# Second batch's features loaded by halves, and W_base products that wait for half a tile, in an adaLN transformer block

## Chip, cores, metric

One core of a Trainium2 chip. The metric is the device time of one execution in microseconds; less is better.

## The reference

Two batches of 1024 tokens with 1024 features go through one block. Six modulation vectors per batch (sa, ca, ga, sb, cb, gb) come from `silu(c) @ wmod`; ga and gb are kept at least 0.25 from zero.

```
h = layernorm(x) * (1 + ca) + sa
x = x + ga * attention(h, wq, wk, wv, wo)      # rotary, causal, 32 heads of 32 features
h = layernorm(x) * (1 + cb) + sb
x = x + gb * (h @ W_base.T + b_base + moe(h))  # 8 experts of rank 16, gated by softmax and a threshold
```

Everything is float32 in and out.

## The kernel before

Each float32 operand of a matmul is held as a rounded part (`_hi`) and a residual (`_lo`), and each product is made three times (hi x hi, hi x lo, lo x hi).

**The attention part** runs over 32 units `u` (two heads of one batch), each of 12 slots `i`: a slot is a tile of the transposed scores, with its exponentials (ScalarE) and its products with the values two slots later. Into PE's stream between them go the row maxima of the next unit (`row`) and pieces of the projections of later heads (`chain(t, n, ...)`, `t` = four heads of one batch, `t` = 0 to 7 for the first batch and 8 to 15 for the second; `n` = 0 to 5: q and k of the first 512 tokens, q and k of the others, v of both). A chain is 24 products, 3 per group `kt` of 128 features, and is cut into four slots of six. It reads the features of the batch from `hT_hi` and `hT_lo` (128 partitions x 8 groups x 1024 tokens).

These two tiles hold the first batch's features until the last products of `t` = 7 have read them: chain (7, 4) for columns `c` = 0, in slots 8 to 11 of unit 12, and chain (7, 5) for `c` = 1, in slots 0 to 3 of unit 13. The second batch's features have been written to `h_scratch` by then, and `load_next_hT(c)` (line 1070 on SP for `hT_lo`, line 1562 on ScalarE for `hT_hi`) brings 512 columns in two DMAs of 1 MB, one per half of the groups. It waits for `proj_mm`, which counts finished chains. The first reader is chain (8, 0), in slots 4 to 7 of unit 13 (line 1245 waits for each half).

The order on each queue is written by hand: on SP the load of `c` = 0 stands in unit 13 behind `stack` (six DMAs that put `rot` into `stk`, for unit 14) and `place_m` (two small DMAs of the maxima, `m_rows`, into `stk`); on ScalarE behind the exponentials of slot 0.

**The second part** runs over 16 tiles `i` of 128 tokens. `phase_b_tensor` makes the products with W_base (line 701) and with the small matrix of experts and gates (line 703), then the transposes of the next tile's normed features (`turn_xn`), the expert products, and the projection with wo of the tile after the next (`project`, only while there is one). The features of a tile come in two halves: DVE modulates (line 810), ScalarE rounds (line 736, `h2_hi_ok`), GpSimd takes the residual (line 904, `h2_lo_ok`). The products of tile `i` wait for both halves, for `ag_cp` (the gates' bank has been copied), and for `y_ev`, which DVE raises when it has read the output bank `ps_s[0]` of the tile before (line 867).

Of the kernel before, what the change touches and what calls it, by code (L numbers as in the profile page):

```python
# [5 lines left out]
F32 = mybir.dt.float32  # L6
# [8 lines left out]
P = 128  # L15
# [3 lines left out]
G = H // GH  # L19
NT = S // P  # L20
KT = D // P
BANK = 512
# [21 lines left out]
NU = len(TILES)  # L44
# [167 lines left out]
def adaln_block(nc, x_in, wq, wk, wv, wo, W_base, b_base, W_gate, W_thr, b_thr, A_w, B_w, c_in, wmod,  # L212
# [3 lines left out]
    h_dram = nc.dram_tensor("h_scratch", [2, D, S], F32, kind="Internal").ap()  # L216
# [6 lines left out]
    with outer:  # L223
        def sem(name):
            return outer.enter_context(nc.semaphore(name))
# [46 lines left out]
        hT_hi = sb("hT_hi", [P, KT, S], F32R)  # L272
# [145 lines left out]
        v_lo_ok = sem("v_lo_ok")  # L418

        proj_mm = sem("proj_mm")  # L420
        rope_mul = sem("rope_mul")
        rope_sin_ok = sem("rope_sin_ok")
        rope_add = sem("rope_add")
# [265 lines left out]
        def phase_b_tensor(pe):  # L689
            def body(hp, e, b, bj, has_next, has_next2):  # L690
                i = tile_of(hp, e)
                pe.wait_ge(h2_hi_ok, 2 * i + 2)
                pe.wait_ge(h2_lo_ok, 2 * i + 2)
                pe.wait_ge(ag_cp, i + 1)
                pe.wait_ge(y_ev, i + 1)
                for c in range(0, D, BANK):
                    for kt in range(KT):
                        hi, lo, cols = h2_hi[:, kt, :], h2_lo[:, kt, :], slice(c, c + BANK)
                        passes = [(hi, wb_hi, ag_hi), (hi, wb_lo, ag_lo), (lo, wb_hi, ag_hi)]
                        for n, (h, w, a) in enumerate(passes):  # L700
                            pe.matmul(ps_s[0][:, cols], h, w[:, kt, cols], start=(kt == 0 and n == 0), stop=False)  # L701
                            if c == 0:
                                mm = pe.matmul(ps_s[1][:, 0:AGW], h, a[:, kt, :], start=(kt == 0 and n == 0),
                                               stop=(kt == KT - 1 and n == 2))
                    if c == 0:
                        mm.then_inc(ag_ok, 1)
                pe.wait_ge(hw_ok, i + 2)
                pe.wait_ge(hwT_lo_ok, i + 1)
                pe.transpose(ps_pv[:, 0:P], hw[:, :, :].rearrange("p e r -> p (e r)"), ident[:, :]).then_inc(hwT_ok, 1)
                if has_next:  # L710
                    turn_xn(pe, i + 1)
                pe.wait_ge(hwT_hi_ok, i + 1)
                pe.wait_ge(hwT_lo_ok, i + 2)
                for c in range(0, D, BANK):
                    mm = three(pe, ps_s[0][:, c:c + BANK], hwT_hi[:, :], hwT_lo[:, :], bt_hi[:, c:c + BANK],
                               bt_lo[:, c:c + BANK], False, True)
                mm.then_inc(y_ok, 1)
                if has_next2:
                    project(pe, i + 2)

            for part in range(2):
                turn_weights(pe, part)
            pe.wait_ge(st_hi, UNITS)
            pe.wait_ge(st_lo, UNITS)
            tile_loops(pe, body)

        def split_a(act, i):
# [231 lines left out]
        def _(sp):  # L959
# [17 lines left out]
            def load_next(tt):  # L977

                n = NT + tt
                if tt:  # L980
                    sp.wait_ge(ln_tr, 2 * n)
                else:
                    sp.wait_ge(mod_sum, MODC)
                sp.dma_start(x_next[:, :], x_rows[n * P:(n + 1) * P, :]).then_inc(ln_x[tt % 2], 16)
# [82 lines left out]
            sp.wait_ge(mod_mm, MODC)  # L1067
            stack(1, 0)

            def load_next_hT(c):  # L1070

                sp.wait_ge(h_st, 2 * 16 * 2 * NT)
                sp.wait_ge(proj_mm, 6 * G - 1 + c)
                for half in range(2):
                    sp.dma_start(hT_lo[:, 4 * half:4 * half + 4, c * BANK:(c + 1) * BANK].bitcast(F32), h_dram[1].rearrange(
                        "(k p) t -> p k t", p=P)[:, 4 * half:4 * half + 4, c * BANK:(c + 1) * BANK]).then_inc(hT_ld[c][half], 16)

            def load_wo(k):
                sp.dma_start(wo_raw[k], wo[k * P:(k + 1) * P, :]).then_inc(wo_ld[k], 16)
# [6 lines left out]
            for u in range(PAIRS):  # L1086
                t, p = u // 2, u % 2
                if u + 1 < PAIRS:
                    sp.wait_ge(st_ok, NS * u)
                    stack(u + 1, 1)  # L1090
                if u == PAIRS - 1:
                    sp.wait_ge(sum_ok, NW * PAIRS)
                    for e in range(2):
                        load_x1(sp, e, e)
                place_m(u, 1)
                if u == 2 * G - 3:
                    load_next_hT(0)
                if p and t + 2 < T:
                    load_w(2, t + 2)
                if 0 <= u - 1 - LN_U < NT:  # L1100
                    store_next(u - 1 - LN_U, 1)
                if u:
                    store_attn(2 * u - 1)
                if u == PAIRS - 4:
                    sp.wait_ge(ln_tr, 4 * NT)
                    for k in range(2):
                        load_wo(k)
                if u == PAIRS - 2:
                    load_early(sp)
                    load_ga(sp)  # L1110
                if u == PAIRS - 1:
                    for n in range(len(stage), len(stage) + 3):
                        load_piece(sp, n)
                if p and t + 3 < T:
                    load_w(0, t + 3)
                if u + 1 < PAIRS:
                    place_m(u + 1, 0)
                if u == 2 * G - 3:
                    load_next_hT(1)
                if u == PAIRS - 3:  # L1120
                    sp.wait_ge(rope_mul, 4 * T)
                    load_a(sp, 0)
                if u == PAIRS - 4:
                    sp.wait_ge(v_hi_ok, 2 * T)
                    sp.wait_ge(v_lo_ok, 2 * T)
                    for k in range(2, 4):
                        load_wo(k)
                if u + 2 < PAIRS:
                    sp.wait_ge(st_ok, NS * u + BANKS_OF[7][-1] + 1)
                    stack(u + 2, 0)  # L1130
                if 0 <= u - LN_U < NT:
                    store_next(u - LN_U, 0)
                if not p and t + 2 < T:
                    load_w(1, t + 2)
                if u == PAIRS - 4:
                    sp.wait_ge(proj_mm, 6 * (T - 1) + 4)
                    for k in range(4, KT):
                        load_wo(k)
                store_attn(2 * u)
                if u == PAIRS - 1:  # L1140
                    for n in range(len(stage) + 3, 2 * len(stage)):
                        load_piece(sp, n)
                if 0 <= u + 1 - LN_U < NT:
                    load_next(u + 1 - LN_U)
                if u == PAIRS - 2:
                    sp.wait_ge(a_lo_ok, 1)
                    load_a(sp, 1)
# [5 lines left out]
        def _(pe):  # L1153
# [69 lines left out]
            def chain(t, n, m0, m1):  # L1223
# [18 lines left out]
                for m in range(m0, m1):  # L1242
                    kt, way = m // 3, m % 3
                    if b and way == 0 and kt % 4 == 0:
                        pe.wait_ge(hT_ld[c][kt // 4], 32)
                    if t == 0 and n in (0, 2) and way == 0:
                        pe.wait_ge(ln_hi, KT * c + kt + 1)
                        if kt % 2:
                            pe.wait_ge(ln_lo, KT // 2 * c + kt // 2 + 1)
                        else:  # L1250
                            pe.wait_ge(ln_lo_even, KT // 2 * c + kt // 2 + 1)
                    w = (w_hi, w_hi, w_lo)[way]
                    h = (hT_hi, hT_lo, hT_hi)[way]
                    mm = pe.matmul(q_bank[(6 * t + n) % 2], w[:, j, kt, :], h[:, kt, cols], start=(m == 0), stop=(m == 3 * KT - 1))  # L1254
                if m1 == 3 * KT:
                    mm.then_inc(proj_mm, 1)

# [166 lines left out]
        def _(act):  # L1424
# [134 lines left out]
                    chunk_stored(act, x - 2)  # L1559
                act.copy(attn_sb[:, x % 2, :], ps_pv[:, 0:BANK // 2]).then_inc(at_ok, 1)  # L1560

            def load_next_hT(c):

                act.wait_ge(h_st, 2 * 16 * 2 * NT)
                act.wait_ge(proj_mm, 6 * G - 1 + c)
                for half in range(2):
                    act.dma_start(hT_hi[:, 4 * half:4 * half + 4, c * BANK:(c + 1) * BANK].bitcast(F32), h_dram[0].rearrange(
                        "(k p) t -> p k t", p=P)[:, 4 * half:4 * half + 4, c * BANK:(c + 1) * BANK]).then_inc(hT_ld[c][half], 16)

            for k in range(FIRST_MOD):  # L1570
                ln_out(2 * k)
# [47 lines left out]
            for u in range(PAIRS):  # L1619
                t, p = u // 2, u % 2  # L1620
                for i in range(NU):
# [10 lines left out]
                        copy_v(*V_AT[u, i])  # L1632
                    row_exps(u + 1, i)
                    softmax_exp(u, i)
                    if u == 2 * G - 3 and i in (0, 4):
                        load_next_hT(i // 4)
                    if (u, i) in VT_AT:
                        copy_vT(*VT_AT[u, i])
                    if i == L1_SLOT:
# [414 lines left out]
```

## Time and profile before

| what | us |
|---|---|
| three runs: median (lowest, highest) | 1658.51 (1657.69, 1659.34) |
| the profiled execution | 1659.32 |
| its span | 1657.4 |
| PE busy | 1584.3 |
| ScalarE busy | 1030.0 |
| DVE busy | 965.7 |
| GpSimd busy | 615.6 |

The attention part takes the time up to about 1220 us, the 16 tiles the rest. PE is busy nearly everywhere, so the places to look at are those where it is not. A timeline row gives an instruction's start and length, engine, line, operation, what it writes and reads, and in brackets how long its engine stood before it and what ended that.

### The profile page before, as it was taken

To read this page: it belongs to the slowest core of one execution; us is meant where nothing else is said; L and a number is where in the kernel's file an instruction comes from. 1 tells how busy PE (TensorE), PEld (TensorE's weight loads), DVE (VectorE), ACT (ScalarE), POOL (GpSimd) and SP (SyncE) were. 2 spreads that over 40 slices of the span, in tenths; PEclk is the share of its full clock that TensorE was granted. 3 is DMA by queue.
4 is the path that set the end of the run, shared out by engine and by line. 5 is a ranking of instruction groups with operands and counts; after the bars stand their busy time and mean duration, and the time that the engine had idled before them with its cause. 6 is when DMAs were issued, how large, how long until landed. Compare 5 with 4: busy or idle time off the path is not lost.

```text
span 1657.4 us, 29434 instructions
## 1 busy us (share of the span) xinstructions
PE 1584.3 (96%) x9530; PEld 1179.2 (71%) x9530; DVE 965.7 (58%) x2932; ACT 1030.0 (62%) x2662; POOL 615.6 (37%) x485
## 2 busy tenths in 40 slices
PE   4899999999999999999999999998989999999996
PEld 3556767667677767777777777775668888888885
DVE  5627577676765746666657566665654545454533
ACT  2347888989889878898898898988520101010100
POOL 3633253443533424234234243237014343433332
PEclk9999999999999999999999999997989999999998
DMA  9673444445443383243323332354431111111110
GB/s 349 225 257 83 110 101 115 117 111 138 126 113 77 88 274 93 60 102 73 83 73 86 97 75 61 91 168 112 101 103 51 63 54 60 64 52 66 48 63 26
DMA packets 172034, 174.43 MB, mean 105 GB/s; under 512 B 21044, under 2 KB 120676, under 8 KB 171896
## 3 DMA queue, kind: packets, MB, share of 16 engines
q1 hardware_dynamic: 169784, 168.54, 36.4%
q10 hardware_dynamic: 2112, 4.19, 0.8%
q8 instruction: 68, 1.11, 0.3%
q14 instruction: 70, 0.57, 0.1%
HBM read 96.65 MB, written 25.18 MB: 74 GB/s over the span
## 4 chain that ended last, share of the span: by engine, by line
PE 70%; DVE 8%; DMA 6%; POOL 6%; issue 6%; ACT 4%; SPq 1%; DVEq 0%; ACTq 0%; POOLq 0%
PE ps_s L1254 14%; PE ps_qkv L1254 13%; PE ps_s L1296 9%; PE ps_pv L1323 9%; PE ps_t L1265 8%; PE ps_s L701 5%; PE ps_qkv L673 3%; PE ps_s L673 3%; DMA x<-in_L_attn_x_dram 2%; POOL h_lo L904 1%; DMA x_start<-in_L_attn_x_dram 1%; DMA out_dram<-x 1%; POOL x L919 1%; DVE rows_sb L1776 1%; POOL xn L917 1%
## 5 line engine op out<-in xcount | busy, mean ns | idle before, releaser
L1516 ACT ACTIVATE rows_sb<-rows_sb,bias_m 128x640 f32<-128x640 f32 (+7 forms) x512 | 396.1, 774 | 12.5
L1776 DVE CUSTOM_DVE_ANT_0 rows_sb<-ps_t,mask 128x512 f32<-128x512 f32 (+3 forms) x512 | 296.8, 586 | 166.8 <-PE ps_t L1265 158.3
L1552 ACT ACTIVATE probsT<-ps_s 128x512 f32<-128x512 f32 (+2 forms) x640 | 321.2, 542 | 41.3 <-PE ps_s L1296 23.5
L1265 PE MATMUL ps_t<-stk 96*128 96x512 f32 (+3 forms) x768 | 269.8, 354 | 9.4 <-DVE smax L1776 7.3
L1296 PE MATMUL ps_s<-stk 98*128 98x512 f32 (+3 forms) x768 | 228.1, 378 | 1.9 <-ACT probsT L1552 1.2
L1802 DVE TENSOR_TENSOR ps_s<-ps_s,mask_t 128x128 f32<-128x128 f32 (+1 forms) x384 | 120.4, 340 | 170.9 <-PE ps_s L1296 167.2
L1296 PEld LDWEIGHTS ps_s<-stk 98*128 98x128 f32 x768 | 128.9, 191 | 84.9 <-issue 52.4
L1265 PEld LDWEIGHTS ps_t<-stk 96*128 96x128 f32 x768 | 147.1, 192 | 58.4 <-DVE smax L1776 12.4
L1937 POOL TENSOR_TENSOR rope_b<-rope_b,rope_sin 128x512 f32<-128x512 f32 x64 | 82.7, 1293 | 281.8 <-DVE rope_b L1761 281.8
L1323 PE MATMUL ps_pv<-probsT,v_all 128*32 128x256 f32 (+1 forms) x2816 | 181.8, 352 | 0.0
L1254 PE MATMUL ps_qkv<-hT_hi,w_hi 128*128 128x512 f32 x384 | 158.9, 414 | 7.9 <-DVE hT_lo L1736 4.0
L1776 DVE CUSTOM_DVE_ANT_0 rows_sb<-ps_t,mask,smax_part 128x128 f32<-128x128 f32 (+3 forms) x256 | 140.8, 550 | 41.9 <-PE ps_t L1265 13.0
L1913 POOL TENSOR_TENSOR w_lo<-w_raw,w_hi 128x512 fp32r<-128x512 f32 x64 | 83.9, 1313 | 213.7 <-ACT w_hi L1464 213.7
L746 ACT ACTIVATE gsm<-ag_out,bthr 128x1 f32<-128x1 f32 x16 | 4.7, 295 | 249.5 <-DVE ag_out L833 249.5
L1254 PE MATMUL ps_s<-hT_hi,w_hi 128*128 128x512 f32 x384 | 155.9, 406 | 1.6 <-DVE rope_b L1761 1.5
L1254 PE MATMUL ps_qkv<-hT_lo,w_hi 128*128 128x512 f32 x384 | 153.3, 399 | 0.0
L1254 PE MATMUL ps_qkv<-hT_hi,w_lo 128*128 128x512 f32 x384 | 153.0, 398 | 0.0
L1254 PE MATMUL ps_s<-hT_lo,w_hi 128*128 128x512 f32 x384 | 151.2, 394 | 0.0
L1254 PE MATMUL ps_s<-hT_hi,w_lo 128*128 128x512 f32 x384 | 151.1, 393 | 0.0
L1323 PEld LDWEIGHTS ps_pv<-probsT,v_all 128*32 128x32 f32 x2816 | 78.2, 110 | 86.7 <-issue 49.4
L1945 POOL TENSOR_TENSOR rot<-rope_b,rot 128x512 fp32r<-128x512 f32 x64 | 84.4, 1318 | 85.3 <-ACT rot L1486 85.3
L701 PE MATMUL ps_s<-wb_hi,h_hi 128*128 128x512 f32 x256 | 108.7, 424 | 7.2 <-POOL h_lo L904 5.1
(213 smaller groups left out, 3049.9 us busy)
## 6 DMA issues: line engine op xcount, KB each, us to landing
stk<-rot SPq DMA_DIRECT2D x384, 128.0 KB, 2.4
probsT<-in_L_wmod_dram SPq DMA_DIRECT2D x5, 2048.0 KB, 10.6
wm_one<-in_L_wmod_dram SPq DMA_DIRECT2D x5, 2048.0 KB, 14.3
w_raw<-in_L_attn_wq_dram SPq DMA_DIRECT2D x16, 512.0 KB, 4.1
w_raw<-in_L_attn_wk_dram SPq DMA_DIRECT2D x16, 512.0 KB, 4.8
w_raw<-in_L_attn_wv_dram SPq DMA_DIRECT2D x16, 512.0 KB, 4.1
attn_scratch<-attn_sb SPq DMA_DIRECT2D x128, 64.0 KB, 2.8
h_scratch<-h_pair SPq DMA_DIRECT2D x32, 256.0 KB, 2.9
```

The source lines that it names most:

```text
L673: mm = pe.matmul(q_bank[c], (a_hi, a_hi, a_lo)[way][:, kt, :], (wo_hi, wo_lo, wo_hi)[way][:, kt, c * BANK:(c + 1) * BANK], start=m % (3 * ...
L701: pe.matmul(ps_s[0][:, cols], h, w[:, kt, cols], start=(kt == 0 and n == 0), stop=False)
L1254: mm = pe.matmul(q_bank[(6 * t + n) % 2], w[:, j, kt, :], h[:, kt, cols], start=(m == 0), stop=(m == 3 * KT - 1))
L1265: pe.matmul(bank[:, 0:c1 - c0], stk[0:3 * HD, u % 2, 0, qt // 4, h, qt % 4 * P:(qt % 4 + 1) * P], stk[0:3 * HD, u % 2, 1, part, h, 0:c1 - ...
L1296: mm = pe.matmul(s_bank[w % 3][:, a * n:(a + 1) * n], stk[0:3 * HD + 2, u % 2, 1, kt // 4, h, kt % 4 * P:(kt % 4 + 1) * P], stk[0:3 * HD + ...
L1323: mm = pe.matmul(ps_pv[to:to + HD, first // 2 * P:BANK // 2], v_all[:, t % 2, kt, at:at + HD], tiles[:, first - at0:4 - at0:2, :], start=k ...
L1516: act.activation(row, row, ACT.Exp, bias=bias_m[:, qt, h:h + 1], scale=SCALE, accum_out=sums[:, qt // 4, h, qt % 4:qt % 4 + 1]).then_inc(s ...
L1552: act.activation(probsT[:, w % 4, hs[0]:hs[-1] + 1, 0:n], s_bank[(NS * u + k) % 3][:, 0:len(hs) * n].rearrange("p (h n) -> p h n", h=len(hs)),
L1776: dve.tensor_tensor_reduce(rows_sb[:, to, at + c0:at + c1], bank[:, 0:n], mask[:, BANK - n:BANK] if last else mask[:, 0:1].broadcast_to([P ...
L1802: dve.tensor_tensor(part, part, mask_t[:, :].unsqueeze(1).broadcast_to([P, len(hs), P]), ALU.add).then_inc(tri_ok, 1)
L1913: pool.tensor_tensor(w_lo[:, j, ks, :].rearrange("p k (h e m) -> p (k h) e m", h=GH, e=2), w_raw[:, (3 * t + j) % 2, ks, :].rearrange("p k ...
L1945: pool.tensor_tensor(rot[:, j, 1, cols].bitcast(F32R), rope_b[:, :], rot[:, j, 0, cols], ALU.subtract).then_inc(rot_lo, 1)
```

## The change

`load_next_hT` loads one half of the groups per call. The first half waits for a new semaphore, `half_mm`, which PE raises when the twelfth product of chain (7, 4), and of chain (7, 5), is done; the second half waits for `proj_mm` as before. For `c` = 0 the first half's calls move up: on SP to the end of unit 12, on ScalarE behind the exponentials of slot 10 of unit 12. For `c` = 1 both halves stay where they were. In `phase_b_tensor` the wait for the features of a tile becomes a wait for the first half ahead of group 0 and one for the second half ahead of group 4.

```diff
         def phase_b_tensor(pe):
             def body(hp, e, b, bj, has_next, has_next2):
                 i = tile_of(hp, e)
-                pe.wait_ge(h2_hi_ok, 2 * i + 2)
-                pe.wait_ge(h2_lo_ok, 2 * i + 2)
                 pe.wait_ge(ag_cp, i + 1)
                 pe.wait_ge(y_ev, i + 1)
                 for c in range(0, D, BANK):
                     for kt in range(KT):
+                        if c == 0 and kt % 4 == 0:
+                            pe.wait_ge(h2_hi_ok, 2 * i + kt // 4 + 1)
+                            pe.wait_ge(h2_lo_ok, 2 * i + kt // 4 + 1)
...
-            def load_next_hT(c):
+            def load_next_hT(c, half):
 
                 sp.wait_ge(h_st, 2 * 16 * 2 * NT)
-                sp.wait_ge(proj_mm, 6 * G - 1 + c)
-                for half in range(2):
-                    sp.dma_start(hT_lo[:, 4 * half:4 * half + 4, c * BANK:(c + 1) * BANK].bitcast(F32), h_dram[1].rearrange(
-                        "(k p) t -> p k t", p=P)[:, 4 * half:4 * half + 4, c * BANK:(c + 1) * BANK]).then_inc(hT_ld[c][half], 16)
+                if half:
+                    sp.wait_ge(proj_mm, 6 * G - 1 + c)
+                else:
+                    sp.wait_ge(half_mm, c + 1)
+                sp.dma_start(hT_lo[:, 4 * half:4 * half + 4, c * BANK:(c + 1) * BANK].bitcast(F32), h_dram[1].rearrange(
+                    "(k p) t -> p k t", p=P)[:, 4 * half:4 * half + 4, c * BANK:(c + 1) * BANK]).then_inc(hT_ld[c][half], 16)
...
+                    if t == G - 1 and n >= 4 and m == 3 * KT // 2 - 1:
+                        mm.then_inc(half_mm, 1)
```

ScalarE's `load_next_hT` changes in the same way.

On SP, from the end of unit 12 to the load in unit 13, before and then with the change (`attn_scratch` is the store of unit 12, `stk<-rot` the stack for unit 14, `stk<-m_rows` the maxima of unit 13):

```order
L1033 DMA attn_scratch<-attn_sb 64x2x128
L1015 DMA stk<-rot 32x2x512 [waits rot_lo,st_ok]
L1015 DMA stk<-rot 32x2x512 x5
L1022 DMA stk<-m_rows 1x8x128 [waits m_ok]
L1022 DMA stk<-m_rows 1x8x128
L1075 DMA hT_lo<-h_scratch 128x4x512 [waits proj_mm,h_st]
L1075 DMA hT_lo<-h_scratch 128x4x512
```

```order
L1036 DMA attn_scratch<-attn_sb 64x2x128
L1080 DMA hT_lo<-h_scratch 128x4x512 [waits half_mm,h_st]
L1018 DMA stk<-rot 32x2x512 [waits rot_lo,st_ok]
L1018 DMA stk<-rot 32x2x512 x5
L1025 DMA stk<-m_rows 1x8x128 [waits m_ok]
L1025 DMA stk<-m_rows 1x8x128
L1080 DMA hT_lo<-h_scratch 128x4x512 [waits proj_mm,h_st]
```

The first of the two loads now stands ahead of the stack and the maxima; the second stays.

On ScalarE, from the exponentials of slot 10 of unit 12 to those of slot 0 of unit 13, before and then with the change:

```order
L1552 ACTIVATE probsT<-ps_s0 128x2x256 [waits pv_ok,tri_ok,st_ok]
L1486 CAST rot<-rope_b 128x512 [waits stacked1_1,stacked0_1,rope_add]
L1464 CAST w_hi<-w_raw 128x512 [waits proj_mm,w_ld0]
...
L1552 ACTIVATE probsT<-ps_s0 128x512 [waits pv_ok,tri_ok,st_ok]
L1567 DMA hT_hi<-h_scratch 128x4x512 [waits proj_mm,h_st]
L1567 DMA hT_hi<-h_scratch 128x4x512
```

```order
L1562 ACTIVATE probsT<-ps_s0 128x2x256 [waits pv_ok,tri_ok,st_ok]
L1579 DMA hT_hi<-h_scratch 128x4x512 [waits half_mm,h_st]
L1496 CAST rot<-rope_b 128x512 [waits stacked1_1,stacked0_1,rope_add]
L1474 CAST w_hi<-w_raw 128x512 [waits proj_mm,w_ld0]
...
L1562 ACTIVATE probsT<-ps_s0 128x512 [waits pv_ok,tri_ok,st_ok]
L1579 DMA hT_hi<-h_scratch 128x4x512 [waits proj_mm,h_st]
```

The first load moved ahead of the rounding of `rot` and of the weights; no other instruction of ScalarE moved.

## Rows read from the trace of the kernel before

**Rows 1.** Windows: stretch, length, busy per engine (instructions), PEclk, DMA share, GB/s.
```profile
580.00:585.00 5.00, 5.00 (x36) 3.54 (x35) 2.20 (x10) 4.49 (x12) 3.26 (x3) 1.00 0.22 47
...
595.00:600.00 5.00, 2.33 (x8) 1.60 (x7) 0.70 (x2) 2.66 (x8) 0.00 (x0) 0.81 1.05 381
...
620.00:660.00 40.00, 40.00 (x260) 29.52 (x260) 25.25 (x90) 35.42 (x96) 17.90 (x14) 1.00 0.36 85
```

**Rows 2.** What PE waited for: total us, times, longest.
```profile
PE ps_s L701 <- POOL h_lo L904: 5.1, 1, 5.1
...
PE ps_qkv L1254 <- DMA hT_lo<-h_scratch: 2.7, 1, 2.7
```

**Rows 3.** Timeline of PE, unit 13, slots 4 and 5.
```profile
594.70 0.72 PE L1296 MATMUL ps_s<-stk 98*128 98x512 f32 x2 [0.66 <-DMA stk<-m_rows]
...
598.33 0.76 PE L1254 MATMUL ps_qkv<-hT_hi,w_hi 128*128 128x512 f32 x1 [2.67 <-DMA hT_lo<-h_scratch]
...
602.00 0.74 PE L1296 MATMUL ps_s<-stk 98*128 98x512 f32 x2
```

**Rows 4.** Timeline of PE, unit 15, the same scores.
```profile
664.42 0.63 PE L1296 MATMUL ps_s<-stk 98*128 98x512 f32 x2
...
667.29 0.73 PE L1296 MATMUL ps_s<-stk 98*128 98x512 f32 x2
```

**Rows 5.** Timeline of PE, slot 2's scores in units 12, 14 and 16.
```profile
556.00 0.40 PE L1296 MATMUL ps_s<-stk 98*128 98x256 f32 x2
...
626.54 0.40 PE L1296 MATMUL ps_s<-stk 98*128 98x256 f32 x2
...
691.92 0.40 PE L1296 MATMUL ps_s<-stk 98*128 98x256 f32 x2
```

**Rows 6.** Timeline of SP's DMA issues, units 12 and 13.
```profile
575.99 1.37 SPq L1033 DMA_DIRECT2D attn_scratch<-attn_sb  x2
582.53 4.87 SPq L1015 DMA_DIRECT2D stk<-rot  x6
...
588.98 0.98 SPq L1075 DMA_DIRECT2D hT_lo<-h_scratch  x2
```

**Rows 7.** Timeline of ScalarE and its DMA issues (ACTq), units 12 and 13.
```profile
580.02 0.58 ACT L1552 ACTIVATE probsT<-ps_s 128x512 f32<-128x512 f32 x1
...
584.31 0.40 ACTq L1567 DMA_DIRECT2D hT_hi<-h_scratch  x1
...
602.12 0.37 ACT L1560 COPY attn_sb<-ps_pv 128x256 f32<-128x256 f32 x1 [4.32 <-PE ps_pv L1323]
```

**Rows 8.** Timeline of PE, unit 12: the twelfth product of chain (7, 4).
```profile
578.06 0.39 PE L1254 MATMUL ps_qkv<-hT_hi,w_lo 128*128 128x512 f32 x1
```

**Rows 9.** DMA queues in 586 to 588 us: packets, MB, share of 16 engines.
```profile
q10 hardware_dynamic: 259, 0.53, 83.9%
q1 hardware_dynamic: 8, 0.00, 0.2%
```

**Rows 10.** The tile hT_lo: landing times of its four loads.
```profile
DMA to landing us min/median/max: 5.1/8.7/11.9
```

**Rows 11.** Timeline of all engines, tiles 14 and 15.
```profile
1625.83 0.39 PE L662 MATMUL ps_s<-bt_hi,hwT_lo 128*128 128x512 f32 x1
...
1629.14 1.22 DVE L867 TENSOR_TENSOR xn<-ps_s,bias 128x1024 f32<-128x1024 f32 x1
...
1629.96 1.26 POOL L904 TENSOR_TENSOR h_lo<-h2t,h_hi 128x512 fp32r<-128x512 f32 x1 [2.23 <-ACT h_hi L736]
...
1631.32 0.77 PE L701 MATMUL ps_s<-wb_hi,h_hi 128*128 128x512 f32 x1 [5.10 <-POOL h_lo L904]
```

**Rows 12.** Timeline of PE and its weight loads (PEld), start of tile 2.
```profile
1281.37 0.40 PE L673 MATMUL ps_s<-wo_hi,a_lo 128*128 128x512 f32 x1
1281.37 0.19 PEld L701 LDWEIGHTS ps_s<-wb_hi,h_hi 128*128 128x128 f32 x1
1281.60 0.40 PE L701 MATMUL ps_s<-wb_hi,h_hi 128*128 128x512 f32 x1
```

More of the change, by code:

```diff
@@ L420, in adaln_block @@
         proj_mm = sem("proj_mm")
+        half_mm = sem("half_mm")
         rope_mul = sem("rope_mul")
@@ L1096, in _ @@
                 if u == 2 * G - 3:
-                    load_next_hT(0)
+                    load_next_hT(0, 1)
                 if p and t + 2 < T:
@@ L1118, in _ @@
                 if u == 2 * G - 3:
-                    load_next_hT(1)
+                    for half in range(2):
+                        load_next_hT(1, half)
                 if u == PAIRS - 3:
@@ L1144, in _ @@
                     load_next(u + 1 - LN_U)
+                if u == 2 * G - 4:
+                    load_next_hT(0, 0)
                 if u == PAIRS - 2:
@@ L1560, in pv_out, with load_next_hT @@
                 act.copy(attn_sb[:, x % 2, :], ps_pv[:, 0:BANK // 2]).then_inc(at_ok, 1)
-            def load_next_hT(c):
+            def load_next_hT(c, half):
                 act.wait_ge(h_st, 2 * 16 * 2 * NT)
[L1565 to L1568, printed above, removed]
+                if half:
+                    act.wait_ge(proj_mm, 6 * G - 1 + c)
+                else:
+                    act.wait_ge(half_mm, c + 1)
+                act.dma_start(hT_hi[:, 4 * half:4 * half + 4, c * BANK:(c + 1) * BANK].bitcast(F32), h_dram[0].rearrange(
+                    "(k p) t -> p k t", p=P)[:, 4 * half:4 * half + 4, c * BANK:(c + 1) * BANK]).then_inc(hT_ld[c][half], 16)
             for k in range(FIRST_MOD):
@@ L1634, in _ @@
                     softmax_exp(u, i)
-                    if u == 2 * G - 3 and i in (0, 4):
-                        load_next_hT(i // 4)
+                    if (u, i) == (2 * G - 4, NU - 2):
+                        load_next_hT(0, 0)
+                    if (u, i) == (2 * G - 3, 0):
+                        load_next_hT(0, 1)
+                    if (u, i) == (2 * G - 3, 4):
+                        for half in range(2):
+                            load_next_hT(1, half)
                     if (u, i) in VT_AT:
```

## The prediction

> **What bounds the kernel now.** I read the windows first. In an ordinary stretch of the attention part (620 to 660 us) PE is busy 40.00 of 40 us at the full clock, with ScalarE next at 35.42 [rows 1]: time that PE loses there nobody gives back, and time that PE is given arrives at the end. The change adds no work and removes none, so it can only win where PE stands still. Next the list of what PE waited for. Two entries belong to the edits: 5.1 us, once, for the residual of the second layer's features (h_lo), and 2.7 us, once, for a DMA that brings hT_lo [rows 2]. "Once" matters: the products with W_base run in 16 tiles, and 15 of them show no such wait. Then the timeline of PE around both places [rows 3, 11], of SP and ScalarE around the first [rows 6, 7], and the queues of the DMA engines there [rows 9].
>
> **Edit 1, the load of the second batch.** What the place costs now: in unit 13, slot 4, PE stands 0.66 us before the scores (it waits for the m rows in stk), runs one row product, stands 2.67 us until hT_lo lands, and reaches the next slot's scores at 602.00 [rows 3]. The same stretch one projection step later, from scores to scores, takes 667.29 - 664.42 = 2.87 us [rows 4]; here it took 602.00 - 594.70 = 7.30 us. The clean measure is the period. The same 98x256 scores come at 556.00, 626.54 and 691.92 [rows 5]: 70.54 us with the stall, 65.38 us without. The whole stall is worth 5.16 us: 0.66 for the m rows, 2.67 for hT_lo, and 1.83 that remain. For those I blame the clock, since the windows give 0.81 of full speed in 595 to 600 us, right after PE stood, and the product after the wait took 0.76 us against 0.39 in a quiet stretch [rows 1, 3, 8]; a mean of 0.81 is part the full 2.4 GHz, part the lower level of 1.2.
>
> Does the edit remove it? The product after which the first half is free (the 12th of chain (7,4)) starts at 578.06 and takes 0.39 [rows 8], so half_mm is up at about 578.5. SP finished its store at 575.99 + 1.37 = 577.36 and has nothing until the stack of 582.53 [rows 6], so it issues hT_lo's first half at about 578.5, not behind the stack and the m rows at 588.98: 10 us earlier. ScalarE meets the new place after the exponentials of slot 10, 580.02 + 0.58 = 580.6 [rows 7]; half_mm has been up for 2 us, so it does not wait, and what is queued behind it (rounding rot, splitting W, the row exponentials) moves by one issue of 0.40 us, which leaves 584.31 in exchange [rows 7]. The second half goes where both went. The load of the other columns (c = 1) keeps its places, after both of its semaphores are met. Net cost on SP, ScalarE and PE: nothing, covered by SP's 5 idle us and ScalarE's exchange.
>
> The DMA engines have room: in 580 to 585 us they are 0.22 busy, some 3.9 us of all of them free; saturated, in 595 to 600, they move 381 GB/s [rows 1]. The 2 MB that go early need 2.1 MB / 381 GB/s = 5.5 us, so some 70% fits ahead of the crowd, and all that follows lands about 4 us earlier. The first halves are in by about 587, 8 us before PE asks. The m rows, which now land at 594.70 behind the stack and 2 MB of ScalarE's queue, should be in by about 592 with PE asking at about 594.0, so I count their 0.66 as gone too. The second half of hT_lo still starts at 588.98; PE wants it two slots after 594.0, at 594.0 + 2 x 2.87 = 599.7. The four hT_lo loads took 5.1 to 11.9 us, median 8.7 [rows 10]: 597.7 by the median, 600.9 at worst. **Term: -5.16 us.** From the other side, at least 1.3 us of wait if the worst landing repeats, or 0.66 if the m rows stay late.
>
> **Edit 2, the wait for half a tile.** In tiles 0 to 13 the features are ready long before PE comes (the list has a single wait), tile 0 waits for W_base, and tile 14's features are covered by the projection with wo. Only tile 15 has no such cover. There PE ends the previous tile's work at 1625.83 + 0.39 and starts at 1631.32, when the second residual (1629.96 + 1.26 = 1631.22) is done [rows 11]. It is tempting to count back to the first half's residual, 3.5 us earlier. But the first W_base product also waits for y_ev: DVE must have read ps_s of tile 14 (line 867), and that runs from 1629.14 to 1630.36 [rows 11], behind both modulations on DVE's queue. So **what is late next** is y_ev, and the start moves from 1631.32 to about 1630.47. The second half's residual is in at 1631.22, before the 13th of the W_base products. PE still stands 4.2 us, so the slow clock after it stays. **Term: -0.85 us**, or about half of it, -0.43, if the clock comes back at the same moment and the time won is worked at half speed.
>
> The price: each of the 16 tiles gets one more instruction with waits in mid-tile, in the loops a register instruction too. Such a start of a tile, with four waits, shows no gap: 1281.37 to 1281.60 to the next, 0.23 us, the ordinary pace [rows 12]. I take 0. If a wait hindered the weight load, its 0.19 us would lie bare 16 times: 3.0 us [rows 12].
>
> **Sum.** 5.16 + 0.85 = 6.0 us. The profiled execution took 1659.32 us (span 1657.4 and 1.9 around it) and would take 1653.3. It is 0.8 above the median of the runs, 1658.51, so the median becomes **1652.5 us**.
>
> **Rivals.** (a) *The m rows stay late.* The 0.66 us remain, the rest goes: 1653.2. For it: they are behind the stack on SP's queue, which now also carries 1 MB of hT_lo. (b) *The wait moves to slot 6*, to hT_lo's second half: 1.3 us, with a slow stretch after it up to 1.3 + 1.83 = 3.1: 1653.8 to 1655.6. Against it: the median landing. (c) *The extra waits cost PE*, up to 3.0 us: 1655.5. Against it: the gapless starts. (d) *ScalarE takes over.* It stood 4.32 us during the stall [rows 7], and this rest it loses; if half of it were needed, PE gets 5.16 - 2.16 = 3.0 of the stall back, 1654.7; if all, 0.84, 1656.8. Against it: at 35.42 of 40 it gains back 1 us in 9. (e) *Slower.* SP's queue now has 1 MB ahead of the stack, while ScalarE's queue has work from 582 on. In 586 to 588 us ScalarE's queue (q10) had 83.9% of the engines and SP's (q1) 0.2%, though the stack was still on its way [rows 9]. If hT_lo and the stack starve so, the row product of slot 4 waits for the stack. With the 1.83 us that follow such a wait it decides once the stack lands later than 594.6 + 6.0 - 1.83 = 598.8, 11.4 us after its last issue (582.53 + 4.87 = 587.4 [rows 6]); hT_lo's longest landing was 11.9 [rows 10]. At 14 us PE would stand from 594.6 to 601.4, 6.8 us and the 1.83 after it, 2.6 more than was won: 1661.1. Against it: q1 is alone on empty engines from 578.5 to 582, when most of the 1 MB moves.
>
> On (e) the Trainium skill has a rule: "DMA: Bandwidth & Descriptors", section "Queues, rings and completion order", says that each DMA engine goes round the queues it has work for, a packet from each in turn. By that rule SP's queue would have about half of the engines beside ScalarE's, and (e) could not happen; the stretch above shows 0.2% against 83.9%, so I leave (e) a chance.
>
> **Chances.** Forecast 0.65, (a) 0.10, (b) 0.06, (c) 0.07, (d) 0.06, (e) 0.06. A measurement of this kernel can tell about 0.2%, 3.3 us, from no change: faster means below 1655.2. The forecast, (a), most of (b), and half of (c) and of (d) lie there, and of the forecast's own chance I move 0.08 to "same", since its main term is one stall in one execution: 0.78. Same 0.16, slower 0.06. The forecast's own range is 1651.0 to 1654.0, with the 0.8 us by which runs differ; (a), (b) and most of (c) and (d) reach to 1656: **1650.8 to 1656.0**.
>
> **What would show it.** Edit 1 is right if PE's list of waits has no hT_lo and no m rows, the period across unit 13 is about 65.4 us, and the clock stays at 1.00 there; SP's first hT_lo issue lies near 578.5. It is wrong if PE waits in slot 4 or 6 for stk or hT_lo, or if ScalarE's exponentials appear as PE's releaser there. Edit 2 is right if tile 15 starts about 0.1 us after line 867 ends, with about 4.2 us of PE standing, released by DVE, not POOL; it is wrong if it gives 3.5 us, or if the starts of tiles or their middles show gaps. Phase ends that hang on a clock of their own, which I see none of, would make the sum wrong.

## The result, and the profile after

The change takes the kernel from 1659.09 us (median of 8 runs, 1657.08 to 1661.38) to 1653.24 us (8 runs, 1651.61 to 1655.95). The ratio, 0.9968 with a 95% interval of 0.9957 to 0.9979, means 5.3 us less, between 3.5 and 7.1. The profiled execution took 1654.56 us with a span of 1652.6, 4.8 less than before.

What PE waited for (answers to [rows 2]):

```profile
PE ps_s L704 <- DVE xn L870: 4.2, 1, 4.2
...
PE ps_t L1275 <- DMA stk<-rot: 1.0, 1, 1.0
```

The DMA of hT_lo and the m rows are gone from the list; the wait of 5.1 us for GpSimd is one of 4.2 us for DVE. A wait of 1.0 us is new: for the stack, which is not on the list of before. One more line grew, from 1.2 to 3.0 us, at a place that no edit touches: `PE ps_pv L712 <- DVE hw`, at the end of tile 0 (see the last section).

The timeline of PE in units 12 to 14 (answers to [rows 3, 5]):

```profile
555.47 0.40 PE L1306 MATMUL ps_s<-stk 98*128 98x256 f32 x2
...
593.42 0.73 PE L1306 MATMUL ps_s<-stk 98*128 98x512 f32 x2
...
595.14 0.47 PE L1275 MATMUL ps_t<-stk 96*128 96x512 f32 x1 [0.99 <-DMA stk<-rot]
...
597.65 0.73 PE L1306 MATMUL ps_s<-stk 98*128 98x512 f32 x2
...
622.12 0.40 PE L1306 MATMUL ps_s<-stk 98*128 98x256 f32 x2
```

From scores to scores slot 4 takes 597.65 - 593.42 = 4.23 us, against 7.30 before. The period across unit 13 is 622.12 - 555.47 = 66.65 us, against 70.54: 3.89 of the 5.16 us are won.

The DMA issues of SP (SPq), and ScalarE's (ACTq) with its next exponentials (answers to [rows 6, 7]):

```profile
578.00 0.37 SPq L1080 DMA_DIRECT2D hT_lo<-h_scratch  x1
582.00 4.63 SPq L1018 DMA_DIRECT2D stk<-rot  x6
...
588.22 0.38 SPq L1080 DMA_DIRECT2D hT_lo<-h_scratch  x1
...
578.79 0.40 ACTq L1579 DMA_DIRECT2D hT_hi<-h_scratch  x1
...
579.48 0.58 ACT L1562 ACTIVATE probsT<-ps_s 128x512 f32<-128x512 f32 x1
...
583.78 0.37 ACTq L1579 DMA_DIRECT2D hT_hi<-h_scratch  x1
```

The issues of the stack, with the KB of each and the median us from issue to landing, in 586 to 587 us:

```profile
stk<-rot SPq DMA_DIRECT2D x1, 128.0 KB, 9.1
```

hT_lo's first half goes out 11 us earlier than before. But the stack's last piece, issued at about 586 us, lands 9.1 us later, at about 595.1: when PE's new wait ends.

The end of tile 14 and tile 15, PE, DVE and GpSimd (answers to [rows 11]; L712 comes behind a tile's last product with W_base):

```profile
1618.68 0.27 PE L712 MATMUL ps_pv<-ident,hw 128*128 128x128 f32 x1
...
1620.97 0.39 PE L664 MATMUL ps_s<-bt_hi,hwT_lo 128*128 128x512 f32 x1
...
1624.26 1.21 DVE L870 TENSOR_TENSOR xn<-ps_s,bias 128x1024 f32<-128x1024 f32 x1
...
1625.07 1.27 POOL L907 TENSOR_TENSOR h_lo<-h2t,h_hi 128x512 fp32r<-128x512 f32 x1 [2.23 <-ACT h_hi L739]
...
1625.58 0.77 PE L704 MATMUL ps_s<-wb_hi,h_hi 128*128 128x512 f32 x1 [4.21 <-DVE xn L870]
...
1631.96 0.44 PE L704 MATMUL ps_s<-wb_lo,h_hi 128*128 128x512 f32 x1
...
1642.41 0.27 PE L712 MATMUL ps_pv<-ident,hw 128*128 128x128 f32 x1
```

The windows of the same kernel (columns as in [rows 1]), in unit 13, at the first tiles and at tile 15:

```profile
595.00:600.00 5.00, 4.86 (x31) 3.63 (x32) 2.19 (x9) 4.32 (x12) 0.00 (x0) 1.00 1.09 332
...
1235.00:1240.00 5.00, 5.00 (x17) 4.13 (x16) 2.55 (x8) 0.62 (x1) 1.28 (x1) 0.57 0.00 0
...
1625.00:1630.00 5.00, 4.42 (x14) 3.77 (x15) 0.47 (x1) 0.00 (x0) 4.85 (x3) 0.50 0.01 3
1630.00:1635.00 5.00, 5.00 (x26) 4.32 (x25) 0.00 (x0) 0.00 (x0) 1.10 (x1) 0.81 0.26 105
```

Unit 13 now runs at the full clock. Tile 15 starts 0.11 us after DVE's read of the bank ends (1624.26 + 1.21), with PE standing 0.89 us less than before. Yet from L712 to L712 it takes 1642.41 - 1618.68 = 23.73 us, as before (1647.29 - 1623.56). The granted clock tells why: it is 0.50 behind the start, the lower of its two levels. A pair of a W_base product and a small product then takes 0.64 us and not 0.34. That lasts from 1625.58 to 1631.96, 6.4 us; before the change it lasted 4.5 (1631.32 to 1635.82). The rows of before, from PE's timeline:

```profile
1623.56 0.27 PE L709 MATMUL ps_pv<-ident,hw 128*128 128x128 f32 x1
...
1635.82 0.44 PE L701 MATMUL ps_s<-wb_lo,h_hi 128*128 128x512 f32 x1
...
1647.29 0.27 PE L709 MATMUL ps_pv<-ident,hw 128*128 128x128 f32 x1
```

The clock fell at different points of the two stands. A window of before, and then one of the change, both while PE stands (the third number from the end is the granted clock):

```profile
1629.00:1631.30 2.30, 0.00 (x0) 0.01 (x1) 1.36 (x2) 0.62 (x1) 1.34 (x2) 0.50 0.00 0
...
1624.00:1625.00 1.00, 0.00 (x0) 0.00 (x0) 1.00 (x3) 0.62 (x1) 0.00 (x0) 1.00 0.00 0
```

Before, the low clock ran from about 1628.9 to 1635.8, and 2.4 us of it passed while PE stood. With the change it ran from about 1625.05 to 1631.9, and only 0.5 us of it passed in the stand. So tile 15 worked 1.9 us more at half speed, which costs about 0.95 us: all that the earlier start had won. Why the clock falls at another point of the stand no run here shows.

### The profile page after: what moved, and what is told of

It reads as the page before. It is cut to its first block, busy times and chain, and to the rows that moved or that the text cites. A ratio compares the mean times of both kernels' runs of the same rounds, so it can differ in the third digit from the quotient of the medians.

```text
span 1652.6 us, 29466 instructions
## 1 busy us (share of the span) xinstructions
PE 1582.2 (96%) x9530; PEld 1176.5 (71%) x9530; DVE 964.8 (58%) x2932; ACT 1029.8 (62%) x2662; POOL 615.7 (37%) x485
## 4 chain that ended last, share of the span: by engine, by line
PE 81%; DVE 6%; ACT 5%; issue 4%; DMA 3%; POOL 1%; SPq 1%; ACTq 0%; DVEq 0%
PE ps_s L1262 13%; PE ps_qkv L1262 13%; PE ps_s L704 11%; PE ps_s L1306 9%; PE ps_pv L1333 9%; PE ps_t L1275 7%; PE ps_qkv L675 5%; PE ps_s L675 5%; PE ps_s L706 1%; ACT probsT L1562 1%; DMA x_start<-in_L_attn_x_dram 1%; ACT rows_sb L1526 1%; DVE rows_sb L1793 1%; PE ps_s L1175 1%; PE ps_t L688 1%
```

## The experiments

Three questions: which edit gave the time; why PE now waits for the stack; what tile 15 really waits for.

### Each edit alone

`load_only` is the change with the waits of `phase_b_tensor` as they were; `half_only` has only the half-tile waits, with the load as before.

```diff
+                pe.wait_ge(h2_hi_ok, 2 * i + 2)
+                pe.wait_ge(h2_lo_ok, 2 * i + 2)
...
-                        if c == 0 and kt % 4 == 0:
-                            pe.wait_ge(h2_hi_ok, 2 * i + kt // 4 + 1)
-                            pe.wait_ge(h2_lo_ok, 2 * i + kt // 4 + 1)
```

> Only the load by halves; the products with W_base wait for both halves again, as before. Theory A (the load brings all of the gain; the half-tile wait brings nothing, because its 0.85 us were worked at the lower clock): about 5.3 us faster than before, ratio 0.9968, the same as the whole change within 0.5 us; tile 15 starts when the second residual is done, PE standing 5.1 us. Rival B (the half-tile wait brings its 0.85 us): 0.85 us slower than the whole change, ratio about 0.9973. In the trace both expect the period across unit 13 at 66.6 us and a wait of about 1.0 us for stk<-rot in slot 4.

Measured: 1654.79 us, ratio 0.9975 [0.9966, 0.9985]; the period across unit 13 is 67.53 us, with a clock of 1.00. Both theories had put 66.6 us there and a wait of 1.0 us for the stack; it was one of 1.75 us for the m rows.

> Only the wait for half a tile; the load as before. Theory A: no change, ratio 0.9995 to 1.0005; tile 15 starts 0.1 us behind DVE's read of the output bank, PE standing 4.2 us instead of 5.1, and the slow stretch after it eats that. Rival B: 0.85 us faster, ratio 0.9995. Rival C (the added waits cost PE time in each of 16 tiles): slower, by up to 3.0 us, ratio up to 1.0018, and the distance between the starts of two tiles above 27.3 us. Period across unit 13: 70.5 us, as before.

Measured: 1657.54 us, ratio 0.9987 [0.9975, 0.9999]; the period is 70.78 us, and PE stands 4.24 us ahead of tile 15. Rival C's slower time is excluded; between A and B the interval does not choose.

Edit 1 alone is worth 4.1 us of runs (2.5 to 5.6), edit 2 alone 2.2 (0.2 to 4.1). The difference between `load_only` and the change, 1.2 us, says the same of edit 2 within intervals that overlap. By the middle values edit 1 is the larger part, and the period across unit 13 goes with it (67.53 us against 70.78); the size of edit 2 no run's time settles.

### The stack's lateness

Theory D: ScalarE's second half of hT_hi, issued at 583.78 in the middle of the stack's six DMAs, takes the engines from them. `hi_late` issues it two slots later.

```diff
-                    if (u, i) == (2 * G - 3, 0):
+                    if (u, i) == (2 * G - 3, 2):
                         load_next_hT(0, 1)
```

> The whole change, but ScalarE issues hT_hi's second half behind the exponentials of slot 2 of unit 13 instead of slot 0, some 6 us later. Theory D (the last stack DMA lands late because ScalarE's queue fills the engines with the second half from 583.8 us on): the stack lands before 592, the wait of 1.0 us in slot 4 is gone, the period across unit 13 falls from 66.6 to about 65.4 us, 1.2 us faster than the whole change. Rival E (the stack is late because SP's own queue has 1 MB of hT_lo ahead of it): the wait stays at about 1 us, 66.6 us. Rival F (the wait moves to the second half in slot 6): no wait for stk, one for hT_hi of 0.5 to 3 us, period 66 to 69 us.

Measured: 1653.54 us, ratio 0.9967 [0.9956, 0.9979]. ScalarE's issue, the stack's last landing, and PE's scores of slots 4 and 5, from three views of `hi_late`:

```profile
589.68 0.37 ACTq L1579 DMA_DIRECT2D hT_hi<-h_scratch  x1
```

```profile
stk<-rot SPq DMA_DIRECT2D x1, 128.0 KB, 4.6
```

```profile
593.86 0.63 PE L1306 MATMUL ps_s<-stk 98*128 98x512 f32 x2
...
596.73 0.73 PE L1306 MATMUL ps_s<-stk 98*128 98x512 f32 x2
```

The last piece lands in 4.6 us and not 9.1, no wait is left, slot 4 takes 2.87 us as in a quiet unit [rows 4], and the period is 65.80. Theory D holds for the landing. Rival E, by which SP's own 1 MB ahead of the stack makes it late, would have kept the wait; rival F's wait in slot 6 is not there either. In this execution the period is 0.85 us shorter than the change's, where 1.2 was expected; the runs' times, the same within their intervals, can't show so little.

Which of the two early halves matters? `lo_early` moves SP's only, `hi_early` ScalarE's only.

```diff
-                    if (u, i) == (2 * G - 4, NU - 2):
-                        load_next_hT(0, 0)
                     if (u, i) == (2 * G - 3, 0):
-                        load_next_hT(0, 1)
+                        for half in range(2):
+                            load_next_hT(0, half)
```

> The change with only SP's part of edit 1: hT_lo's first half goes out early, ScalarE issues both halves of hT_hi behind the first slot of unit 13, as before the change. Theory K (the transfer that PE waited for was hT_lo, and moving it alone is enough): no wait for hT_lo, period of the 98x256 scores 65.8 to 66.7 us, time within 1 us of 1653.2. Theory L (ScalarE's 2 MB at once hold the engines, so what stands behind on SP's queue, the stack and the m rows, still lands late): a wait of 1 to 4 us in slot 4 for stk, period 67 to 70.5 us, 1654.5 to 1657.

Measured: 1652.42 us, ratio 0.9970 [0.9957, 0.9983]; no wait in unit 13, period 66.03. With only hT_lo's first half ahead of them, the stack's first pieces land in 2.4 us (4.8 in the change) and its last, issued at about 585.5, in 7.8. Theory K holds: moving hT_lo alone is enough.

```diff
                 if u == 2 * G - 3:
-                    load_next_hT(0, 1)
+                    for half in range(2):
+                        load_next_hT(0, half)
...
-                if u == 2 * G - 4:
-                    load_next_hT(0, 0)
```

> The change with only ScalarE's part of edit 1: hT_hi's first half goes out early, SP issues both halves of hT_lo behind the stack and the m rows at about 589, as before the change. Theory K (hT_lo's own late issue makes the wait): it needs to land within about 8 us of 589, the landings before were 5.1 to 11.9 with a median of 8.7, so a wait of 1 to 3 us for hT_lo stays in slot 4 and the period is 67 to 70.5 us; 1654.5 to 1657. Theory L (the crowd on ScalarE's queue made it): with 1 MB less ahead of it hT_lo lands in 5 to 7 us, no wait, period about 65.8; 1653.

Measured: 1653.29 us, ratio 0.9963 [0.9950, 0.9976]; the period is 66.61. In the timeline of PE the wait is for hT_lo again:

```profile
595.19 0.47 PE L1261 MATMUL ps_qkv<-hT_hi,w_hi 128*128 128x512 f32 x1 [1.00 <-DMA hT_lo<-h_scratch]
```

So K's wait is there, at the low end of its 1 to 3 us, but the time is L's, and the period lies between the two. Issued at 588.19, hT_lo's first half is in when that wait ends, 7.0 us later; before the change it took 598.33 - 588.98 = 9.35 [rows 3, 6]. Less of a crowd alone takes most of the stall away, too: either half early is nearly enough.

### What tile 15 waits for

The prediction named DVE's read of tile 14's output bank, queued behind both modulations, as what is late next. `y_early` takes the change and, for tile 14 only, puts that read between the two modulations.

```diff
-                if has_next:
+                if has_next and not has_next2:
+                    modulate_half(i + 1, bj, 0)
+                    dve.wait_ge(xt_ok, 2 * (i + 1) + 2)
+                elif has_next:
                     modulate(i + 1, bj)
...
                     dve.tensor_tensor(xn[:, :], ps_s[0][:, :], bias[:, :], ALU.add).then_inc(y_ev, 1)
+                    if not has_next2:
+                        modulate_half(i + 1, bj, 1)
```

> The whole change, and for tile 14 alone DVE reads the output bank (which raises y_ev) ahead of the modulation of the second half of tile 15's features instead of behind it. Theory G (y_ev is what tile 15 waits for, and the half-tile wait pays once it is out of the way): tile 15 starts about 0.1 us after the first half's residual, PE standing 1.6 us instead of 4.2; 2.6 us faster than the whole change at least, up to 5.6 us if the clock no longer falls. Rival H (the modulation that moves back makes the second half late): the second residual comes 1 us later, at about 5.5 us after the start, still ahead of the 13th product at the lower clock; with the full clock PE waits some 1 us there, and the gain is 2 to 3 us.

Measured: 1650.14 us, ratio 0.9950 [0.9935, 0.9965]. Its timeline of PE, DVE and GpSimd at tile 15, and one window:

```profile
1621.40 0.39 PE L664 MATMUL ps_s<-bt_hi,hwT_lo 128*128 128x512 f32 x1
...
1621.93 1.23 DVE L873 TENSOR_TENSOR xn<-ps_s,bias 128x1024 f32<-128x1024 f32 x1 [0.62 <-PE ps_s L664]
...
1622.03 1.27 POOL L912 TENSOR_TENSOR h_lo<-h2t,h_hi 128x512 fp32r<-128x512 f32 x1 [7.68 <-ACT h_hi L739]
...
1623.43 1.37 DVE L813 TENSOR_SCALAR h2t<-ps_t,scale_b,shift_b 128x128 f32<-128x128 f32 x4 [0.28 <-POOL h_lo L912]
...
1623.44 0.47 PE L704 MATMUL ps_s<-wb_hi,h_hi 128*128 128x512 f32 x1 [1.65 <-POOL h_lo L912]
...
1625.53 1.30 POOL L912 TENSOR_TENSOR h_lo<-h2t,h_hi 128x512 fp32r<-128x512 f32 x1 [2.23 <-ACT h_hi L739]
...
1637.37 0.27 PE L712 MATMUL ps_pv<-ident,hw 128*128 128x128 f32 x1
```

```profile
1625.00:1630.00 5.00, 5.00 (x31) 4.34 (x30) 0.00 (x0) 0.46 (x1) 4.39 (x3) 1.00 0.00 0
```

DVE's read fits where DVE stood anyway: it needs GpSimd's first residual before its second modulation (2.13 us of idle in the change, 0.28 left). PE stands 1.65 us, until the first residual is in; the clock stays at 1.00, and from L712 to L712 tile 15 takes 18.24 us instead of 23.73. Of these 5.49 us the shorter stand is 4.21 - 1.65 = 2.56 and the clock the other 2.93. The second residual is done at 1625.53 + 1.30 = 1626.83 us, 3.4 us after the start, and PE never waits for it, so rival H's wait is not there. The runs alone would not tell G from H: by the two ratios `y_early` is 3.0 us faster than the change, with wide intervals.

`y_early_no_half` is `y_early` with the whole-tile wait of before, to see if edit 2 is needed for that.

```diff
+                pe.wait_ge(h2_hi_ok, 2 * i + 2)
+                pe.wait_ge(h2_lo_ok, 2 * i + 2)
...
-                        if c == 0 and kt % 4 == 0:
-                            pe.wait_ge(h2_hi_ok, 2 * i + kt // 4 + 1)
-                            pe.wait_ge(h2_lo_ok, 2 * i + kt // 4 + 1)
```

> Edit 1 as in the change; in tile 14 VectorE reads the output bank between its two modulations, as in y_early; but each tile waits for both halves of its features at its start, as before the change. Theory G (the two only help together): the first product with W_base then waits for the second residual, which in y_early ended 5.0 us after the previous tile's last product (1626.83 against 1621.80), so PE stands about 5.1 us, the clock falls again, and the time is that of load_only, 1654.8 us (1653.5 to 1656). Theory H (the late reading of the bank was the whole trouble): PE starts as in y_early after about 1.7 us and the time is 1650.1 us.

Measured: 1655.58 us, ratio 0.9978 [0.9967, 0.9988], apart from `y_early`'s interval. PE's start of tile 15:

```profile
1627.42 0.77 PE L703 MATMUL ps_s<-wb_hi,h_hi 128*128 128x512 f32 x1 [5.08 <-POOL h_lo L911]
```

Theory G: the early read alone does nothing that the runs show, since the whole-tile wait holds PE until the second residual. Most of edit 2's worth comes only together with the early read.

### The best of both, and the price of a wait

`y_early_hi_late` is the change with the edits of `y_early` and `hi_late` together; `y_early_lo_early` is the change with those of `y_early` and `lo_early`.

> y_early and hi_late together: VectorE reads tile 14's output bank early, and ScalarE issues the second half of hT_hi two slots later. Theory D (ScalarE's second half crowds out the stack): no wait for stk in unit 13 and a period of the 98x256 scores of about 65.8 us; 1649.4 us. Theory E (the stack's landing varies by itself): a wait of 0.2 to 1.8 us for stk or the m rows comes back, period 66 to 67.5, 1650.1 us. Both give the tail of y_early: PE stands about 1.7 us ahead of tile 15 and the clock stays at 1.00 behind it.

Measured: **1647.22 us, ratio 0.9931 [0.9918, 0.9944]**, by its ratio the fastest version here, with an interval apart from those of both kernels, and 2 to 3 us below what the two theories forecast: no wait in unit 13, period 65.68, the stack's last landing in 4.1 us, a stand of 1.63 us ahead of tile 15 and 18.24 us through it.

> y_early and lo_early together: VectorE reads tile 14's output bank between its two modulations, and of edit 1 only SP's part is made (ScalarE issues both halves of hT_hi where it did before the change). Theory M (lo_early had no wait in unit 13 because hT_lo's first half has the engines to itself and is in before the stack starts): again no wait for stk or hT_lo, period of the 98x256 scores 65.8 to 66.1 us, tail as in y_early (PE stands 1.7 us, clock 1.00), so the time of y_early_hi_late, 1647.2 us (1646 to 1649). Theory N (that execution was lucky; both halves of hT_hi at once hold back the stack or hT_lo's second half): a wait of 1 to 3 us in slot 4 to 6 and 1648.5 to 1651.

Measured: 1648.61 us, ratio 0.9940 [0.9921, 0.9959]; the period is 66.37 with a wait of 0.71 us for the m rows, tile 15 takes 18.23 us. So `lo_early`'s freedom from waits was partly luck, as theory N said, though less than the 1 us N asked for; its time lies in both ranges and does not choose.

`many_waits` puts the change's two waits ahead of each of the 8 groups of a tile.

```diff
-                        if c == 0 and kt % 4 == 0:
+                        if c == 0:
                             pe.wait_ge(h2_hi_ok, 2 * i + kt // 4 + 1)
```

> The change with the wait for the second layer's features ahead of each of the 8 blocks of a tile instead of two: 6 more places in each of 16 tiles, 96 in all. The prediction took the price of such a wait as 0, with a bound of 0.19 us each. Theory I (free): 14 tiles between the ends of tiles 1 and 14 take 355 us as in the runs so far (355.0 to 355.4), time 1653.2 within 1.5. Theory C (each bares a weight load): 84 more of them between those ends at 0.19 us are 16 us, 371 us, and the time is about 1671.

Measured: 1651.72 us, ratio 0.9952 [0.9936, 0.9968]. From the end of tile 1 to that of tile 14 (13 tiles and 78 more places, not 14 and 84) it took 356.10 us, against 354.88 to 355.44 in the other eleven executions: 0.7 to 1.2 us more, at most 0.016 us a place, not 0.19. The waits are as good as free.

### The two places over all executions

All numbers are us, from the one profiled execution of each kernel; "at the lower clock" counts from the start of tile 15.

| kernel | wait in unit 13 | period | stand ahead of tile 15 | at the lower clock | L712 to L712 |
|---|---|---|---|---|---|
| before | 0.66 m rows + 2.67 hT_lo | 70.54 | 5.10 | 4.5 | 23.73 |
| half_only | 0.62 m rows + 2.95 hT_lo | 70.78 | 4.24 | 5.7 | 23.42 |
| the change | 0.99 stack | 66.65 | 4.21 | 6.4 | 23.73 |
| load_only | 1.75 m rows | 67.53 | 5.09 | 5.1 | 23.99 |
| y_early_no_half | 1.25 stack | 67.01 | 5.08 | 6.4 | 24.62 |
| y_early | 0.23 m rows | 66.08 | 1.65 | 0 | 18.24 |
| many_waits | none | 65.86 | 4.22 | 5.0 | 23.07 |
| hi_late | none | 65.80 | 4.22 | 6.4 | 23.77 |
| y_early_hi_late | none | 65.68 | 1.63 | 0 | 18.24 |
| lo_early | none | 66.03 | 4.22 | 3.7 | 22.39 |
| y_early_lo_early | 0.71 m rows | 66.37 | 1.65 | 0 | 18.23 |
| hi_early | 1.00 hT_lo | 66.61 | 4.22 | 6.4 | 23.72 |

The change, `load_only`, `y_early_no_half`, `y_early` and `many_waits` have the same code in unit 13; their waits run from 0 to 1.75 us, 0.84 on average. Both executions with ScalarE's second half late have none.

## Why the prediction was right or wrong

**What bounds the kernel: right.** PE was the place to look: what the change won in unit 13 came from PE's stand there and the clock behind it.

**The early issue and the wait for hT_lo: right.** SP issues at 578.00 (578.5 was forecast), the first halves are in at 583.3 and 586.8 ("by about 587"), and in every kernel with SP's early half the wait for hT_lo is gone. The clock holds 1.00 across unit 13. hT_lo's second half, the subject of rival (b), landed in 9.3 us, at 597.5, and PE never waited for it in the change.

**"All that follows lands about 4 us earlier": wrong.** This is the step that failed. The two early halves did not clear the way for the stack. SP's queue had the engines to itself until 582 us; only then came hT_hi's first half, issued at 578.79 (580.6 was forecast), with 105.0% of the engines in 583 to 584 us and 103.6% in the next, while the stack, issued from 582.00 on, was under way. Its first pieces took 4.8 us to land, against 2.4 before. hT_hi's second half still went out at 583.78 into the stack's issues. The stack's last piece took 9.1 us, against 7.9 before, and held PE for 0.99 us. `hi_late` shows the cause: with that half away the piece lands in 4.6 us. The m rows came in time in this execution, and late by 0.23 and 1.75 us in two others with the same loads. The prediction's own sign of a wrong edit 1, a wait in slot 4 for stk, was there.

**The size of term 1: 5.16 us was too much.** 3.89 came. With no wait at all the period is 65.68 to 66.03 us, not the 65.38 that was read from the next units: 0.3 to 0.65 us of the 5.16 came back in no execution. The rest of the 1.27 us is the stack.

**Edit 2's start: right; its term unsettled by time.** The start hangs on DVE's read, PE stands 4.21 us, and it comes 0.84 to 0.89 us earlier than without the edit in each execution. The 3.5 us to which it is tempting to count back were not there. In the profiled execution 0.00 of the 0.85 us remained, below the other value of 0.43: counted from the tile's start, the clock came back 1.9 us later than before, and not 0.87 as it would have at an unchanged moment. Over the executions in which PE stood for over 4 us, the six with the half-tile wait take 23.35 us from L712 to L712 and the three without it 24.11: 0.76 us less. But the time that the tile spends at the lower clock runs from 3.7 to 6.4 us with the half-tile wait and from 4.5 to 6.4 without it, and half of such a spread is more than the term.

**The added waits at 0: right**, by `many_waits`.

**The rivals.** (a) has its mechanism, a late arrival in slot 4, but in the change it was the stack that was late. (c) is excluded by `many_waits`. (d): ScalarE lost its rest of 4.32 us (0.51 at the same place) and never held PE. (e): the stack on SP's queue did come late, but by 1 us: the landing of 9.1 us stays below the 11.4 from which (e) begins to decide.

On (e), the Trainium skill ("DMA: Bandwidth & Descriptors", section "Queues, rings and completion order") says that an engine goes round the queues that it has work for, packet by packet; by that rule two busy queues would get a like share. In some stretches the shares are far from alike: in `y_early`, where the stack was issued from 583.44 us on and its first piece landed 4.8 us later, the DMA queues (packets, MB, share of 16 engines) read thus in 584 to 586 us, and then in 586 to 588:

```profile
q10 hardware_dynamic: 388, 0.79, 103.8%
q1 hardware_dynamic: 3, 0.00, 0.6%
...
q1 hardware_dynamic: 221, 0.38, 78.8%
q10 hardware_dynamic: 116, 0.20, 29.4%
```

In others they come nearer: before the change, in 589 to 591 us, ScalarE's queue had 60.5% and SP's 42.5%. Whether SP's packets stood ready at the engines in the uneven stretches no run here shows, so these rows neither bear the rule out nor refute it.

**The sum.** Term by term the profiled execution got 3.89 of 5.16 and 0.00 of 0.85; the missing 2.1 us were made up in part by 0.9 us won where nothing was changed (0.53 ahead of unit 12, the rest after unit 14). So the median of 1653.24, 0.7 above the 1652.5 forecast, is nearer than the steps deserve: in part that is luck. The same holds against 1659.09, the median of before over more runs: 5.85 us less, where 6.0 was forecast. "Phase ends that hang on a clock of their own, which I see none of" was wrong as well: see the last section.

## What to carry to other kernels

When a load is moved out of a crowd, list every transfer that shares the queues there, and ask of each when it will now land: here the load that was late came in time, and the stack in front of it became the late one, until another 1 MB was moved too. When several semaphores release one instruction, free all that are late or none: the half-tile wait alone took on average 0.8 us off tile 15, less than executions differ by, the early read alone nothing, both together over 5. A stand of PE costs more than its length where the granted clock falls with it.

## What was not expected of the hardware

**One queue can have nearly all the engines for some 2 us, and then the other.** The rows above show it in `y_early`. In the change the turns follow the order of the issues: SP's queue (hT_lo, issued at 578.00) has 105.2% in 581 to 582 us, ScalarE's (hT_hi, 578.79) 105.0% in 583 to 584, SP's (the stack, from 582.00) 91.6% in 585 to 586. Whether the order of issue makes them, no run separates. The landing of one DMA varies: the stack's last piece took 7.7 to 9.1 us with the same code.

**ScalarE issues a DMA ahead of the exponentials that stand before it in its program.** The change's issue is at 578.79, while the exponentials of slot 10 start at 579.48.

**At tile 15 the clock fell with each stand of 4.2 us or more and with none of 1.65, but the length of a stand alone does not decide it.** Ahead of tile 1, in `load_only`, PE stood only 1.31 us and soon after 0.48 us, and the granted clock was 0.50 in 1236 to 1238 us. At the same place it stood 2.95 and 0.33 us in the change, and the clock is 0.57 in 1235 to 1240 us; in `y_early` it stood 0.88 and 0.47 us, and the clock is 1.00:

```profile
1235.00:1240.00 5.00, 3.64 (x20) 2.96 (x20) 3.25 (x8) 0.89 (x2) 0.99 (x2) 1.00 0.00 0
```

From the end of tile 0 to that of tile 1 it took 1263.68 - 1233.35 = 30.33 us in the change and 1263.85 - 1235.96 = 27.89 in `y_early`, whose code there is the same: 2.4 us that a single execution gains or loses with no edit. Over the twelve executions the stretch took 27.80 to 30.51 us.
